# Moving store issues ahead of loads, and the gate stage onto eight PSUM banks, in a two-stage convolution kernel

### What is the reference?

```python
# x: (16, 32, 128, 128) float32, _gn = normalisation of each channel of each image
x = x + L0(_gn(x))     # rfft2; keep 32+32 rows and 32 columns of bins; complex 32x32 channel mix per bin; irfft2
x = x + L1(_gn(x))
def L1(x):
    q  = conv2d(conv2d(x, q_w, 0), q_dw, 1, groups=32)        # 1x1, then 3x3 per channel
    kv = conv2d(conv2d(x, kv_w, 0), kv_dw, 3, groups=64)      # 1x1, then 7x7 per channel
    k, v = kv[:, :32], kv[:, 32:]
    out = unpatchify(ifft2(fft2(patchify(q, 8)) * fft2(patchify(k, 8))).real)
    out = (out - mean) / sqrt(var + 1e-5) * ln_w + ln_b       # over the channels of a pixel
    return conv2d(out * v, proj_w, 0) + proj_b
```

### What was edited?

**SyncE's queue.** All stores of spectra are issued before any load of `Y`; the loads of the constant tables stand ahead of chunk 2's stores; the three later `basis` loads and image 1's `x1` now stand ahead of image 1's `Y`.

```diff
@@ -559,22 +561,19 @@
             sp.wait_ge(s1_col_dft, 2 * B)
             load_basis(sp, 0)
             for n in range(CHUNKS):
-                if n == CHUNKS - 1:
+                if n == 2:
                     for dst, src in ((tables_sb, tables), (small_w_sb, small_w)):
                         sp.dma_start(dst[:, :], src).then_inc(consts_in, 16)
                 store_spectra(sp, n, STORES_SP[n], y_out[n])
-                if n > 0:
-                    sp_spectra_chunk(sp, n - 1)
-            sp_spectra_chunk(sp, CHUNKS - 1)
+            for n in range(CHUNKS):
+                sp_spectra_chunk(sp, n)
             sp_x(sp, 0)
-            load_basis(sp, 1)
-            sp_spectra(sp, 1)
-
             sp.wait_ge(mixed, 2 * CHUNKS)
-            for n in range(2, 4):
+            for n in range(1, 4):
                 load_basis(sp, n)
             sp.wait_ge(joined, 2 * CHUNKS)
             sp_x(sp, 1)
+            sp_spectra(sp, 1)
 
 
             sp.wait_ge(xs_zero, 2)
```

```diff
@@ -475,12 +476,13 @@
             first, n = HL // 2, b * 2 + 2 * d
             sp.wait_ge(xh_made, n + 1)
             for hl in range(first):
-                load(0, xh, 0, PB // 2, hl)
+                load(0, xh, 0, XH_SPLIT, hl)
             sp.wait_ge(xh_made, n + 2)
             for hl in range(first):
-                load(0, xh, PB // 2, TILES, hl)
+                load(0, xh, XH_SPLIT, TILES, hl)
                 load(2, xh, 0, TILES, hl)
-            sp.wait_ge(xl_made, n + 2)
+            sp.wait_ge(xl_made, b + d + 1)
+            sp.wait_ge(pads_zero, n + 2)
             for hl in range(first):
                 load(1, xl, 0, TILES, hl)
             for hl in range(first, HL):
```

**Residual.** GpSimd's scaling of `x1` for image 1 waits for that image's first filters:

```diff
@@ -598,31 +597,19 @@
...
         def pool_residual(pool, n):
 
 
+            if n > 1:
+                pool.wait_ge(dw_filled, (n - 1) * 24 + 1)
             nc.gpsimd.tensor_tensor(gst[:, 8:9], gst[:, 4:5], projb_sb[:, :], ALU.add).then_inc(res_bias, 1)
             settle(pool)
             pool.wait_ge(res_bias, n)
-            pool.wait_ge(xl_made, 2 * n)
+            pool.wait_ge(xl_made, n)
...
```

```diff
-V_BANK = (1, 2, 3, 4, 5)
+V_BANK = (1, 2, 3, 4, 5, 6, 0, 7)
...
-WARM = {"mix": 8, "last_quarter": 5, "spectra": 6, "gate": 12, "inverse": 4}
+WARM = {"mix": 8, "last_quarter": 5, "spectra": 4, "late_spectra": 4, "turn": 10}
...
+        def dve_scale(dve, u):
+
+
+            for c in range(2 * u, 2 * u + 2):
+                last = nc.vector.scalar_tensor_tensor(o_sb[:, :, c, :], o_sb[:, :, c, :], lnw_sb[:, c:c + 1],
+                                                      rstd.rearrange("p (s n) -> p s n", s=2), ALU.mult, ALU.mult)
+            last.then_inc(scaled, 1)
...
+                last = nc.vector.scalar_tensor_tensor(o_sb[:, :, c, :], o_sb[:, :, c, :], lnb_sb[:, c:c + 1],
+                                                      by_half(bank[V_BANK[u]][:, :])[:, k], ALU.add, ALU.mult)
...
```

```diff
@@ -895,25 +882,27 @@
                 pe_qk(b, u)
                 pe_inv(b, u - 2)
 
-            for part in range(2):
-                pe_v(b, part)
-                pe_warm(WARM["inverse"] * part, 0)
-                pe_inv(b, 6 + part)
-            pe_warm(WARM["inverse"], 0)
+            pe_v(b, 0)
+            pe_inv(b, 6)
+            pe_v(b, 1)
+            pe_v(b, 2, (0,))
+            pe_inv(b, 7)
+            pe_v(b, 2, (1,))
             pe.wait_ge(summed, b * 7 + 7)
             for e in range(2):
                 last = nc.tensor.matmul(bank[0][:, NP:2 * NP], fold_sb[:, :], acc[:, e * NP:(e + 1) * NP],
                                         start=(e == 0), stop=(e == 1))
             last.then_inc(mu_filled, 1)
-            pe_v(b, 2)
+            pe_v(b, 3, (0,))
             for k in range(8):
                 pe_var(b, k)
             pe.wait_ge(var_copied, b + 1)
             nc.tensor.matmul(bank[7][:, NP:2 * NP], fold_sb[:, :], chsum, start=True, stop=True).then_inc(var_filled, 1)
-            for u in range(3, UNITS):
-                if u == len(V_BANK):
-                    pe_warm(WARM["gate"], 6)
+            pe_v(b, 3, (1,))
+            for u in range(4, UNITS):
                 pe_v(b, u)
+            pe.wait_ge(gated, b * 8 + 1)
+            pe_warm(WARM["turn"], V_BANK[0])
 
             pe_turn(b, 0)
             for jc in range(7):
```

More of the change, by code:

```diff
@@ L807, in pe_qk, with pe_v @@
                 last.then_inc(dw_filled, 1)
[L809 removed]
+        def pe_v(b, u, channels=(0, 1)):
             pe = nc.tensor
[L812 removed]
             if b == 0 and u == 0:
                 pe.wait_ge(toep_in, 16)
[L815 to L817 removed]
+            if V_BANK[u] in (4, 5):
                 pe.wait_ge(qk_out, b * 16 + 16)
[L819 to L821 removed]
+            elif V_BANK[u] == 6:
+                pe.wait_ge(o_out, b * 8 + 7)
+            elif V_BANK[u] == 0:
+                pe.wait_ge(cen, b * 4 + 4)
+            elif V_BANK[u] == 7:
+                pe.wait_ge(ln_rstd, b + 1)
+            for i in channels:
+                last = pe_filter(V_BANK[u], [(1, 4 * CI[1] + e * C16 + 2 * u + i) for e in range(2)], i)
+            if 1 in channels:
+                last.then_inc(dw_filled, 1)
         def pe_inv(b, u):
@@ L1185, in act_body @@
             nc.scalar.activation(rstd, bank[7][:, NP:2 * NP], ACT.Sqrt, bias=eps_sb[:, :]).then_inc(ln_std, 1)
-            for k in range(3):
-                act_affine(act, b, k)
+            for u in range(SCALED_ON_ACT):
+                act_affine(act, b, u)
             for jc in range(8):
@@ L1515, in dve_body @@
             dve.wait_ge(ln_rstd, b + 1)
-            for u in range(UNITS):
-                if u == 0:
-                    dve_norm(dve, 0)
-                    dve_norm(dve, 3)
-                if u == 2:
-                    dve_affine_last(dve, b)
-                dve_gate(dve, b, u)
+            dve_norm(dve, 0)
+            dve_norm(dve, 1)
+            dve_scale(dve, 6)
+            dve_scale(dve, 7)
+            dve_gate(dve, b, 0)
+            dve_gate(dve, b, 1)
+            dve_norm(dve, 2)
+            dve_gate(dve, b, 2)
+            dve_gate(dve, b, 3)
+            dve_shift_gate(dve, b, 6)
+            dve_gate(dve, b, 4)
+            dve_gate(dve, b, 5)
+            dve_shift_gate(dve, b, 7)
             for jc in range(7):
```

74 lines of the change are left out of this document (24 added, 50 removed).

### Where does the old version spend its time?

One profiled execution on the slowest core, in us unless ns is written; L12 is line 12 of the kernel. 1 busy time (PEld: TensorE's weight loads), 2 busy tenths in 40 slices (PEclk: granted clock), 3 DMA queues, 4 the chain that ended last, 5 costly groups with the idle time before them and its releaser, 6 DMA issues.

```text
span 356.0 us, 8941 instructions; the slowest of 8 cores (347.7 to 356.0 us)
## 1 busy us (share of the span) xinstructions
PE 291.7 (82%) x3894; PEld 208.6 (59%) x3894; DVE 174.3 (49%) x285; ACT 177.3 (50%) x331; POOL 42.3 (12%) x45
## 2 busy tenths in 40 slices
PE   1989896771539688699999978869999999999894
PEld 1965764551537678555576643536865576545563
DVE  1856241220005687624465477954722465466832
ACT  1564762120225948556695824713756695344431
POOL 4000011030000190000000030910000000004300
PEclk9999998796587999989999989989999999999998
DMA  7999999955659889715531544904235531300026
GB/s 199 269 365 320 334 325 328 302 137 144 210 144 229 270 174 186 237 31 121 131 79 32 119 96 87 165 1 113 68 85 126 132 79 31 89 2 0 2 73 163
DMA packets 28310, 53.38 MB, mean 150 GB/s; under 512 B 4072, under 2 KB 18536, under 8 KB 25192
## 3 DMA queue, kind: packets, MB, share of 16 engines
q1 hardware_dynamic: 27440, 52.26, 54.4%
q10 hardware_dynamic: 576, 0.30, 0.4%
q0 software_dynamic: 256, 0.26, 0.3%
HBM read 32.49 MB, written 5.24 MB: 106 GB/s over the span
## 4 chain that ended last, share of the span: by engine, by line
PE 65%; DMA 9%; ACT 8%; DVE 8%; issue 6%; SPq 3%; DVEq 0%; ACTq 0%
PE bank L782 24%; DMA spectra<-ys 7%; PE bank L772 6%; PE bank L741 5%; PE bank L874 5%; PE bank L685 4%; PE bank L726 4%; PE bank L839 3%; PE bank L950 3%; PE bank L861 3%; SPq L536 2%; PE bank L698 2%; ACT xk L1126 2%; DVE o_sb L1482 2%; PE bank L848 2%
## 5 line engine op out<-in xcount | busy, mean ns | idle before, releaser
L782 PE MATMUL bank<-xk,T 128*64 128x256 f32 x768 | 98.9, 411 | 6.0 <-DVE o_sb L1468 4.2
L782 PEld LDWEIGHTS bank<-xk,T 128*64 128x64 f32 x768 | 58.4, 141 | 45.4 <-issue 12.2
L1163 ACT ACTIVATE qks<-bank 64x512 f32<-64x512 f32 x64 | 37.9, 592 | 31.2 <-PE bank L782 30.9
L1432 DVE TENSOR_TENSOR qks<-qks 128x512 f32<-128x512 f32 x32 | 20.5, 688 | 42.5 <-DMA qks<-qks 42.5
L772 PE MATMUL bank<-w,xs 96*128 96x48 f16 x1088 | 33.0, 183 | 5.1 <-issue 2.3
L1424 DVE COPY xk<-bank 128x480 f32<-128x480 f32 (+1 forms) x52 | 30.0, 623 | 12.7 <-PE bank L772 12.5
L772 PEld LDWEIGHTS bank<-w,xs 96*128 96x128 f16 x1088 | 30.6, 96 | 9.4 <-issue 4.6
L1126 ACT ACTIVATE xk<-bank 128x480 f32<-128x480 f32 x60 | 32.0, 572 | 5.7 <-PE bank L772 4.9
L726 PE MATMUL bank<-tables_sb,Y 128*32 128x64 f32 x512 | 13.1, 270 | 18.2 <-DMA Y<-spectra 11.6
L1368 DVE SCALAR_TENSOR_TENSOR x<-bank,x 128x512 f32<-128x512 f32 x16 | 11.1, 692 | 30.8 <-PE bank L741 30.5
L625 POOL TENSOR_TENSOR o_sb<-o_sb,tmp 128x1024 f32<-128x1024 f32 x4 | 13.3, 3336 | 106.2 <-DVE tmp L1514 106.2
(11 more groups left out here) (107 smaller groups left out, 383.9 us busy)
## 6 DMA issues: line engine op xcount, KB each, us to landing
Wm<-in_mix_w SPq DMA_DIRECT2D x16, 1024.0 KB, 28.0
xt<-in_x_by_row SPq DMA_DIRECT2D x8, 512.0 KB, 12.0
x<-in_x SPq DMA_DIRECT2D x4, 1024.0 KB, 13.1
qks<-qks SPq DMA_DIRECT2D x64, 64.0 KB, 2.0
qks<-qks SPq DMA_DIRECT2D x32, 128.0 KB, 2.3
out_y<-x SPq DMA_DIRECT2D x32, 128.0 KB, 2.2
xs<-xh SPq DMA_DIRECT2D x12, 272.0 KB, 6.0
basis<-in_basis SPq DMA_DIRECT2D x4, 784.0 KB
```

What stands on the lines that cost most here:

```text
L782: last = nc.tensor.matmul(bank[to][64 * e:64 * e + 64, i * NP:(i + 1) * NP], T[:, g * GC + ch, t, :], xk[:, ch, :, t:t + PB].rearrange("p ...
L1163: last = nc.scalar.activation(dst[e][u % RING][64 * e:64 * e + 64], bank[4 + ty][64 * e:64 * e + 64, :], ACT.Copy)
L1432: last = nc.vector.tensor_tensor(KS[e][u % RING], QQ[e][u % RING], KS[e][u % RING], ALU.mult)
```

### How fast was the old version?

| | us |
|---|---|
| median of the timed runs | 357.32 |
| the profiled execution | 357.77 |
| its span on the slowest core, core 1 | 356.0 |
| spans of the eight cores | 347.7 to 356.0 |
| TensorE busy with matmuls | 291.7 (82%) |
| VectorE busy | 174.3 (49%) |
| ScalarE busy | 177.3 (50%) |
| GpSimd busy | 42.3 (12%) |

### What did the forecast say?

No single bound: TensorE leads at 82% busy and loses time in gaps between stages. Terms sum to -18.2 us on core 1 (339.6), but only -15.0 on core 2 (341.7), less 0.45 for the median: 341.3 us, range 337 to 349.

### Faster or slower?

The kernel now needs 3.0% less time.

The changed kernel takes **346.72 us** (median of 11 runs, 345.52 to 357.52), the kernel before beside it on the same chip 357.88 (10 runs, 355.39 to 360.06): ratio **0.9695**, 95% interval 0.9653 to 0.9737. Forecast were 341.3 with a range of 337 to 349. It is faster, as forecast, and inside the range, but the median is 5.4 us above the forecast: 16.0 us of gain were forecast, and against the kernel before beside it 11.2 came. Some executions of any kernel here fall into a slower state (three of these 11, the 357.52 among them, one of four of stores_only and one of six of toep_early), so the medians here are of all executions, the ratios and their intervals of the others alone.

The account below looks back on a forecast made before the run.

Parts of the forecast that it names:

- Stores first: SyncE's last spectra stores ahead of `Y` loads: rows(0) start at 85.7 on core 1, -7.4 us; -5.2 on core 2.
- Bulk loads ahead of `Y`: Before rows(1): 6.6 MB of `x1` and `basis` moving ahead of image 1's `Y` make TensorE wait, +1.3 us.
- rival 1: Before rows(1): bulk loads crawl, rows(1) start no earlier than before, a new wait for the old; 347.4 us, chance 0.14.
- Code: TensorE's pauses for its own instructions: -1.0 us in rows(1), 0 in rows(0) with +2 as bad end.
- rival 4: In rows(0): TensorE's code waits until all 6.6 MB of bulk loads are through; slower, 353.6 us, chance 0.04.
- Halves, mean and variance: Image 0: VectorE makes all of `xl`, 0; channel sum without GpSimd beside it -1.8, variance -1.0; -2.8 us together.
- Gate stage: Reciprocal's end to first turn: 9.9 us in both images, from 16.3 and 11.8, so -6.4 and -1.9 us.
- rival 2: At the gate stage: ScalarE or TensorE's fallen clock bounds it, 2.3 us an image; 345.9 us, chance 0.14.
- The ten warm matmuls then leave about 1 us idle, so I charge no clock: Ahead of the turns in the gate stage: TensorE idles about 1 us, and no clock loss is charged.
- Which core: Whole kernel: core 1 falls to 339.6 us, but core 2 may be last, span 339.9, time 341.7.

Follow-up runs that it names:

- stores_only: Changed kernel with the loads behind the last stores in the order of before (image 1's `Y` ahead of `basis` 2 and 3): 342.22 us, ratio 0.9614.
- toep_early: order_turn16 with the 2 MB load of `T`'s third part asked for ahead of the `xs` loads: 345.84 us, ratio 0.9647, on another chip.
- turn16: Changed kernel with 16 instead of 10 warm matmuls ahead of the turns: 342.19 us, ratio 0.967.
- order_turn16: Changed kernel with the edits of stores_only and turn16 together: 342.59 us, ratio 0.9607.
- hold_rest: order_turn16 with image 1's `Y`, `basis` 1 to 3 and image 1's `x1` held until rows(0) filled their last bank: 341.98 us, ratio 0.959.

### Why was the prediction right, and where it was not?

- **Stores first**: right. Rows(0) start at 86.2 on core 1 (forecast 85.7) and 87.1 on core 2 (87.1). Two errors cancel: the store took 4.56, more than the 3.2 taken and the 4.0 of the upper end, and `Y` 2.58 instead of 3.2. On the slowest cores the last join comes at 80 to 82, not at 79.
- **Bulk loads ahead of `Y`**: +1.3 was booked for core 1, which paid 0; others paid 0.4 to 3.75. It is rival 1's mechanism in small, not its size.
- **Code**: that the pause is TensorE waiting for its own code, called a reading and not a row in the prediction, is what the traces show. The pause in rows(1) went as said, but of the microsecond booked only 0.5 came on core 1: the step took TensorE's pause for time on the path where ScalarE's high halves and copies end last. In rows(0) the 0 was right; rival 4 did not come, 2.9 to 4.5 us with a longer tail behind. Its argument from a pause of just 0.77 under the weights was that of one core: before, cores 0, 2 and 4 paused 3.5 us there.
- **Halves, mean and variance**: -2.8 booked, -4.7 on core 1 (body to folds 56.4 to 53.0, folds to reciprocal 11.7 to 10.4). 1.4 of it is that its clock no longer fell at the body, which happened before on six cores. Folds to reciprocal are 10.4 on all cores now; before, four cores whose clock stayed up had 10.3 already, so this part is a gain only for the cores at the half clock.
- **Gate stage**: -6.4 and -1.9 booked, -6.0 and -1.6 measured on core 1; the short gate was sized 0.06 us too small. ScalarE did not bound it: that part of rival 2 is wrong.
- **"The ten warm matmuls then leave about 1 us idle, so I charge no clock"**: this is the step that failed. They left 1.69, and the clock fell on three cores in both images, 3 us that stand in the slowest spans of the profiled execution. It is the clock part of rival 2, which was given 1.3 an image and a chance of 0.14. With it the forecast would read 344.3. The whole kernel does not show these 3 us when they are given back, as turn16 and order_turn16 say.
- **Which core**: the forecast followed cores 1 and 2 and took the later. Their own sums were 3.5 and 5.3 us too long, and still the slowest core ended 4.0 us behind the 339.9 booked for core 2. Of these 3.0 are the turns, the rest the later join and the body's clock, less what was booked too high. Luck has a part in the number: the gains of these two cores were booked 3.5 and 5.3 us too small, and that hides most of what the clock and the later join cost the slowest one. The other 1.4 of the 5.4 missing is the median, which was booked 0.45 below the profiled execution and lies 0.97 above it. The mean of the eight spans fell by 13.6 us (351.7 to 338.1), the largest by 12.1.

hold_rest is the fastest of the kernels run, 0.959 against 0.9695 with intervals that do not meet; order_turn16 is simpler and, within what was measured, as fast. Open is how much of their gain over the changed kernel each edit holds, since turn16 and stores_only were not timed beside the changed kernel, nor beside each other.

### What carries over to other kernels?

When a stage is shortened on one engine, look at how long TensorE now waits ahead of the next burst, and fill that wait to its end: 6 more warm matmuls did not delay the turn here, and where they were missing 1.5 us an image were lost on some cores. Whether the whole kernel gains by it has to be timed; here it was seen against no warm matmuls (3.9 us), and not against ten. Cost a change for all cores: a loss that meets three of eight cores can set the time of the kernel. A pause of TensorE that no semaphore explains can be looked up: count its instructions, and see whether the pause stands at a multiple of 256 behind another one. And a pause or a late load that is moved from one place of a full DMA queue turns up at the next: each order of loads tried behind the stores freed 1 to 3.2 us in one stretch and lost half of it or more in another.
